# Handing weights over transposed, summing W3·W4 in two parts, and bias rows by way of DRAM

## The edit

The host hands over W1, W2 and W3 transposed, b1 to b3 as 128 x 8 columns, and G1 and G2 already repeated over the 128 partitions. All turns of W3 and W2, the DMA transpositions of W1 and the matmuls that spread G1, G2 and the biases are gone. W34 is summed in two parts, row blocks 0 to 3 and 4 to 7 of the inner index: ScalarE copies the first part out of PSUM in f32 (`keep_w34`), and VectorE adds it to the second (`add_w34`). x tiles 0 and 1 are loaded once row block 5 of both weights has landed, tiles 2 and 3 after row block 7. The bias rows b3·W4 and u are computed as eight columns of 64 one-column matmuls (`cb_col` after step 2, `u_col`), stored to DRAM and read back spread over all partitions. The operations that build the feed-forward weights move from the start to steps 12 to 21 on VectorE.

```diff
 def sync_program(e):
-        e.wait_ge(d_w4b, 16)
         for k in range(4):
+            e.wait_ge(d_w34[5 if k < 2 else 7], 32)
             e.dma_start(xg[k], x_d[rows(k), :]).then_inc(d_xg[k], 16)
...
 def gpsimd_program(e):
+        for j in range(8):
+            load_rows(W3T, w3_d, j, 1, d_w34[j])
+            load_rows(W4raw, w4_d, j, 1, d_w34[j])
...
 def vector_program(e):
+        def add_w34(m, h):
+            e.wait_ge(s_w34m, 16 + 8 * h + m + 1)
+            if m == 0:
+                e.wait_ge(s_w34p, 8 * h + 8)
+            e.tensor_add(W34[:, m, 512 * h:512 * (h + 1)], part[h][:, m, :], fbank[m]
+                         ).then_inc(s_w34e, 1)
...
+        for m in range(8):
+            add_w34(m, 0)
         stats(0)
         stats(1)
+        add_w34(0, 1)
         shift(0)
+        add_w34(1, 1)
+        shift(1)
+        for m in range(2, 6):
+            add_w34(m, 1)
+        evict_group(("xn", 0))
+        add_w34(6, 1)
+        add_w34(7, 1)
         stats(2)
-        shift(1)
-        evict_group(("xn", 0))
         shift(2)
         stats(3)
         for k in range(NT):
             step(k)
...
-            if 10 <= k < 17:
-                weight_op(2 * k - 13)
-                weight_op(2 * k - 12)
-            elif 17 <= k < 24:
-                weight_op(k + 4)
+            if 12 <= k < 21:
+                for n in range(3 * k - 36, 3 * k - 33):
+                    weight_op(n)
+            elif k == 21:
+                weight_op(27)
...
 def scalar_program(e):
+        def keep_w34(m, h):
+            e.wait_ge(s_w34m, 8 * h + m + 1)
+            e.activation(part[h][:, m, :], fbank[m], AF.Identity).then_inc(s_w34p, 1)
...
+        for h in range(2):
+            for m in range(8):
+                keep_w34(m, h)
         ln_rstd(0)
         ln_rstd(1)
+        evict_group(("xn", 1))
         ln_rstd(2)
         ln_rstd(3)
...
 def tensor_program(e):
+        def fold34(q, h):
+            def mac(m, j):
+                return e.matmul(fbank[m], W3T[:, j, rows(m)], W4half[h][:, j, :],
+                                start=(j == 4 * q), stop=(j == 4 * q + 3))
+            def free(m):
+                n = 16 * q + 8 * h + m
+                if 8 <= n < 24:
+                    e.wait_ge(s_w34p, n - 7)
+                elif n >= 24:
+                    e.wait_ge(s_w34e, n - 23)
+            for j in (4 * q, 4 * q + 1):
+                if h == 0:
+                    e.wait_ge(d_w34[j], 32)
+                    for m in range(8):
+                        if j == 4 * q:
+                            free(m)
+                        mac(m, j)
+            if h == 0:
+                e.wait_ge(d_w34[4 * q + 2], 32)
+                e.wait_ge(d_w34[4 * q + 3], 32)
+            for m in range(8):
+                if h == 1:
+                    free(m)
+                    mac(m, 4 * q)
+                    mac(m, 4 * q + 1)
+                mac(m, 4 * q + 2)
+                mac(m, 4 * q + 3).then_inc(s_w34m, 1)
+        fold34(0, 0)
+        fold34(0, 1)
+        fold34(1, 0)
+        fold34(1, 1)
+        turn(("xn", 0))
+        turn(("xn", 1))
...
-        def u_row():
-            for h in range(2):
-                e.wait_ge(s_ae, 15 + h)
+        def u_col():
+            e.wait_ge(s_ae, 15)
+            for m in range(8):
                 for j in range(8):
-                    mm = e.matmul(bank[2 + h], b2rep[:, j, :],
-                                  W1T[:, j, h * 512:(h + 1) * 512],
+                    mm = e.matmul(bank[2][:, m:m + 1], W1T[:, j, rows(m)], b2c[:, j:j + 1],
                                   start=(j == 0), stop=(j == 7))
```

More of the change, by code:

```diff
@@ L36, in build_nc @@
     x_d = nc.dram_tensor("x", [T, D], F32, kind="ExternalInput").ap()
[L37 to L42, removed]
+    w1_d = nc.dram_tensor("W1T", [D, D], F32, kind="ExternalInput").ap()
+    w2_d = nc.dram_tensor("W2T", [D, D], F32, kind="ExternalInput").ap()
+    w3_d = nc.dram_tensor("W3T", [D, D], F32, kind="ExternalInput").ap()
     w4_d = nc.dram_tensor("W4", [D, D], F32, kind="ExternalInput").ap()
+    b1_d = nc.dram_tensor("b1", [128, 8], F32, kind="ExternalInput").ap()
+    b2_d = nc.dram_tensor("b2", [128, 8], F32, kind="ExternalInput").ap()
+    b3_d = nc.dram_tensor("b3", [128, 8], F32, kind="ExternalInput").ap()
     b4_d = nc.dram_tensor("b4", [D], F32, kind="ExternalInput").ap()
[L45 to L48, removed]
+    g1r_d = nc.dram_tensor("G1R", [128, 512], F32, kind="ExternalInput").ap()
+    g2r_d = nc.dram_tensor("G2R", [128, 64], F32, kind="ExternalInput").ap()
+    g1i_d = nc.dram_tensor("G1I", [128, 512], F32, kind="ExternalInput").ap()
+    g2i_d = nc.dram_tensor("G2I", [128, 64], F32, kind="ExternalInput").ap()
     br_d = nc.dram_tensor("brl", [512], F32, kind="ExternalInput").ap()
@@ L55, in build_nc @@
     q_d = nc.dram_tensor("q_scratch", [NGRP, 128, 4096], BF16, kind="Internal").ap()
+    cb_d = nc.dram_tensor("cb_scratch", [D], F32, kind="Internal").ap()
+    u_d = nc.dram_tensor("u_scratch", [D], F32, kind="Internal").ap()
     es = ExitStack()
@@ L79, in build_nc @@
     XS2 = E(nc.sbuf_tensor("XS2", [128, 4, 128], BF16))
-    b1c = E(nc.sbuf_tensor("b1c", [128, 8], BF16))
+    bc = E(nc.sbuf_tensor("bc", [128, 3, 8], BF16))
+    rowc = E(nc.sbuf_tensor("rowc", [128, 2, 8], F32))
     cc = E(nc.sbuf_tensor("cc", [128, 9], F32))
@@ L118, in build_nc @@
     bias_in = y[:, 1, :]
-    W3raw = V[:, 8:16, :]
+    W3T = V[:, 8:16, :]
     W4raw = V[:, 16:24, :]
-    W2raw = V[:, 24:32, :]
     W2T = XT[:, :, 3072:4096]
-    W1raw = A
     W1T = V[:, 24:32, :]
-    W3T = XT[:, :, 3072:4096]
     W4half = [W4raw[:, :, 0:512], W4raw[:, :, 512:1024]]
@@ L134, in build_nc @@
     aflat = A.rearrange("p a n -> p (a n)").bitcast(F32)
[L135 to L138, removed]
     g1x = [Wf[:, :, 1024 + 256 * ri:1280 + 256 * ri].bitcast(F32)
@@ L143, in build_nc @@
            for ri in range(2)]
[L144 to L147, removed]
+    bcol = cb[:, 0:24]
+    b1c, b2c, b3c = bc[:, 0, :], bc[:, 1, :], bc[:, 2, :]
+    part = [aflat.rearrange("p (m n) -> p m n", m=8),
+            V[:, 0:8, :].bitcast(F32)]
     gtf = gtflat.bitcast(F32)
@@ L150, in build_nc @@
                   .rearrange("p (q b e) -> p q b e", q=2, b=32) for v in range(2)]
-    rep = ub.bitcast(BF16).rearrange("p (s j n) -> p s j n", s=2, j=8)
-    b2rep = rep[:, 0]
-    b3rep = rep[:, 1]
+    b2rep = ub[:, 0:512].bitcast(BF16).rearrange("p (j n) -> p j n", j=8)
     ring = E(nc.psum_tensor("ring", [128, 2048], F32))
@@ L165, in build_nc @@
     b21, b22 = V[:, 16:32, 0:512], V[:, 16:32, 512:1024]
[L167 to L171, removed]
+    fbank = [bank[0], bank[1], obank[2], obank[3], obank[0], obank[1], bank[2], bank[3]]
     def sem(name):
         return E(nc.semaphore(name))
-    s_gtp, s_w3tp, s_w34m = sem("gtp"), sem("w3tp"), sem("w34m")
-    s_xtp, s_vmm, s_w2tp = sem("xtp"), sem("vmm"), sem("w2tp")
-    s_cm, s_am, s_ubm = sem("cm"), sem("am"), sem("ubm")
+    s_w34m, s_xtp, s_vmm, s_cbm = sem("w34m"), sem("xtp"), sem("vmm"), sem("cbm")
+    s_cm, s_am, s_um = sem("cm"), sem("am"), sem("um")
     s_gmm, s_smm, s_vp = sem("gmm"), sem("smm"), sem("vp")
@@ L182, in build_nc @@
     s_pt = [sem("pt0"), sem("pt1")]
-    s_idf, s_g1e, s_rep, s_cbe = sem("idf"), sem("g1e"), sem("rep"), sem("cbe")
+    s_rep, s_cbe, s_cbv = sem("rep"), sem("cbe"), sem("cbv")
     s_wdv = sem("wdv")
     s_bns, s_bna, s_vep, s_nmr = sem("bns"), sem("bna"), sem("vep"), sem("nmr")
-    s_c, s_ub, s_su, s_c2 = sem("c"), sem("ub"), sem("su"), sem("c2")
+    s_c, s_uc, s_su, s_c2 = sem("c"), sem("uc"), sem("su"), sem("c2")
     s_rraw, s_rrow = sem("rraw"), sem("rrow")
@@ L195, in build_nc @@
     s_ye, s_yf, s_yh = sem("ye"), sem("yf"), sem("yh")
-    s_g2e, s_g1x, s_g2x = sem("g2e"), sem("g1x"), sem("g2x")
-    s_ln, s_rstd, s_w34e = sem("ln"), sem("rstd"), sem("w34e")
+    s_ln, s_rstd = sem("ln"), sem("rstd")
+    s_w34p, s_w34e = sem("w34p"), sem("w34e")
     s_vev, s_ae, s_gev, s_exp, s_f = sem("vev"), sem("ae"), sem("gev"), sem("exp"), sem("f")
@@ L202, in build_nc @@
     s_xs, s_t1, s_t4 = sem("xs"), sem("t1"), sem("t4")
-    d_g1 = [sem("d_g1r"), sem("d_g1i")]
-    d_g2, d_bb, d_bc = sem("d_g2"), sem("d_bb"), sem("d_bc")
-    d_w1t = [sem(f"d_w1t{k}") for k in range(4)]
[L207 to L211, removed]
+    d_g, d_bb, d_bc = sem("d_g"), sem("d_bb"), sem("d_bc")
+    d_w34 = [sem(f"d_w34{k}") for k in range(8)]
+    d_cbs, d_cbl = sem("d_cbs"), sem("d_cbl")
+    d_us, d_ul = sem("d_us"), sem("d_ul")
+    d_w2t = [sem(f"d_w2t{k}") for k in range(4)]
+    d_w1t = [sem(f"d_w1t{k}") for k in range(4)]
     d_xg = [sem(f"d_xg{k}") for k in range(4)]
@@ L221, in step_groups @@
     def step_groups(k):
[L222 to L226, removed]
+        return [("xn", k + 2)] if k + 2 < NPE else []
+    groups = [("xn", 0), ("xn", 1)] + [g for k in range(NT) for g in step_groups(k)]
     seq = {g: q for q, g in enumerate(groups)}
```

(259 more changed lines are left out.)

## What the kernel has to compute

```python
xn = layernorm(x)                                   # x: (8, 4096, 1024), f32
Q, K, V = xn @ W1 + b1, xn @ W2 + b2, xn @ W3 + b3  # W: (1024, 1024)
attn = softmax(Q @ K.T / 32) @ V @ W4 + b4
W_real = einsum('abcd,cefg->abefdg', G1_R, G2_R).reshape(512, 512)   # W_imag alike
xr, xi = split(xn, 2)
ffn = concat([xr @ W_real.T - xi @ W_imag.T + bias_real,
              xr @ W_imag.T + xi @ W_real.T + bias_imag])
out = x + attn + ffn
```

## Where the time went without the edit

| | us |
|---|---|
| median of 3 runs (1236.03 to 1236.06) | 1236.04 |
| the profiled execution: its own time | 1236.01 |
| its span on the slowest core (8 cores: 1229.9 to 1234.5) | 1234.5 |
| TensorE matmuls busy | 1215.0 (98%) |
| VectorE busy | 701.2 (57%) |
| ScalarE busy | 273.4 (22%) |
| GpSimd busy | 177.8 (14%) |

### One profiled run, no edit

The page is one execution under the profiler, slowest core; times in us unless marked ns, Lnnn a source line. Parts: engine busy times, 40 slices in busy tenths (PEclk is TensorE's granted clock), DMA queues, the critical chain, the costliest instruction groups (busy, mean ns, idle before and its releaser), DMA issues.

```text
span 1234.5 us, 16974 instructions; the slowest of 8 cores (1229.9 to 1234.5 us)
## 1 busy us (share of the span) xinstructions
PE 1215.0 (98%) x5822; PEld 557.9 (45%) x5822; DVE 701.2 (57%) x1239; ACT 273.4 (22%) x499; POOL 177.8 (14%) x125
## 2 busy tenths in 40 slices
PE   7999999999999999999999999999999999999998
PEld 4454444444444444444444444444444444444443
DVE  4458460878787775454544545455454554645553
ACT  3453333122122221121111211212112112121120
POOL 2332124666662100000000000000000000000000
PEclk9999999999999999999999999999999999999999
DMA  9899674476664544242442424424254342533433
GB/s 137 201 245 232 148 149 139 165 218 220 215 225 144 146 93 112 43 120 61 111 111 61 120 53 118 111 60 120 44 128 99 73 119 44 128 83 88 112 81 90
DMA packets 202324, 153.21 MB, mean 124 GB/s; under 512 B 170984, under 2 KB 173056, under 8 KB 201216
## 3 DMA queue, kind: packets, MB, share of 16 engines
q1 hardware_dynamic: 195424, 135.32, 43.3%
q0 software_dynamic: 5456, 8.39, 4.6%
q10 hardware_dynamic: 1360, 8.41, 1.9%
HBM read 76.60 MB, written 41.94 MB: 96 GB/s over the span
## 4 chain that ended last, share of the span: by engine, by line
PE 91%; DMA 4%; DVE 4%; issue 1%; POOL 0%; SPq 0%; ACT 0%; DVEq 0%; POOLq 0%; ACTq 0%
PE ring L1109 36%; PE po L1156 18%; PE pf L1156 13%; PE pf L927 4%; PE po L927 4%; PE ring L945 4%; PE ring L1036 2%; DMA y<-x 2%; DVE T L580 1%; PE po L1064 1%; PE pf L1070 1%; DMA T<-x 1%; PE po L1057 1%; PE po L997 1%; PE pf L945 1%; DMA V<-W 1%
## 5 line engine op out<-in xcount | busy, mean ns | idle before, releaser
L1109 PE MATMUL ring<-XT,gq 128*128 128x512 bf16 x2048 | 452.5, 379 | 0.0
L632 DVE TENSOR_REDUCE mx<-ring 128x1 f32<-128x512 f32 x256 | 176.2, 690 | 239.6 <-PE ring L1109 239.4
L1109 PEld LDWEIGHTS ring<-XT,gq 128*128 128x128 bf16 x2048 | 200.4, 98 | 241.6
L892 ACT ACTIVATE Et<-ring,ngm 128x1024 bf16<-128x1024 f32 x128 | 141.5, 1110 | 629.6 <-DVE ngm L645 618.7
L1156 PE MATMUL po<-T,PT 128*128 128x512 bf16 x512 | 119.7, 383 | 2.1 <-DVE PT L681 2.1
L1156 PE MATMUL pf<-V,PT 128*128 128x512 bf16 x512 | 115.7, 379 | 0.0
L1156 PE MATMUL po<-V,PT 128*128 128x512 bf16 x512 | 115.6, 379 | 0.0
L945 PE MATMUL ring<-XT,T 128*128 128x512 bf16 x448 | 101.4, 379 | 0.0
L1156 PEld LDWEIGHTS po<-T,PT 128*128 128x128 bf16 x512 | 50.5, 99 | 64.0 <-issue 4.7
L1156 PEld LDWEIGHTS po<-V,PT 128*128 128x128 bf16 x512 | 50.1, 98 | 60.4
L1156 PEld LDWEIGHTS pf<-V,PT 128*128 128x128 bf16 x512 | 50.1, 98 | 60.4
(11 more groups left out here) (129 smaller groups left out, 1008.6 us busy)
## 6 DMA issues: line engine op xcount, KB each, us to landing
T<-x SPq DMA_DIRECT2D x30, 512.0 KB, 5.4
y<-y_scratch SPq DMA_DIRECT2D x30, 512.0 KB, 4.6
out<-y SPq DMA_DIRECT2D x30, 512.0 KB, 3.8
y<-x SPq DMA_DIRECT2D x26, 512.0 KB, 5.3
y_scratch<-y SPq DMA_DIRECT2D x18, 512.0 KB, 3.8
gq<-q_scratch SPq DMA_DIRECT2D x32, 256.0 KB, 3.1
q_scratch<-PT ACTq DMA_DIRECT2D x7, 1024.0 KB, 7.9
y_scratch<-T SPq DMA_DIRECT2D x14, 512.0 KB, 3.5
```

Source lines behind the costliest of these rows:

```text
L632: e.reduce_max(mx8[:, b:b + 1], bank[b % 4], axis=AX.X).then_inc(s_smx, 1)
L892: e.activation(Et[:, a:a + 1024], ring[:, 1024 * v:1024 * (v + 1)], AF.Exp, bias=ngm[:, h:h + 1], scale=SCALE, accum_out=r4[:, t % 2, 2 * ...
L1109: mm = e.matmul(bank[b], gq[:, t % 2, c, :], XT[:, c, tb * 512:(tb + 1) * 512], start=(c == 0), stop=(c == 7))
```

## On the chip

The edit cost 3.3% of the run time.

The changed kernel takes 1276.9 us at the median, the kernel before 1236.05 us beside it: a ratio of 1.0329 (95% interval 1.0305 to 1.0352).

What follows compares the result with a forecast made beforehand. TensorE was taken to bound the kernel, except for the weight stream of the first 32 us and the LayerNorm chain before V. 4.1 us lost against 3.7 saved made practically nothing: 1236.4 us, range 1232.6 to 1239.6.

Steps and rivals of the forecast that it cites:

- 4.1 us lost ahead of the V stage: Start of the kernel: V was to begin at about 54.6 us instead of 50.48, 4.1 us later.
- net about 3.7 us saved on the binding engine: TensorE behind the V start: eight W2 turns leave (3.5 us), the u row shrinks, a bias column comes; about 3.7 us saved.
- priced the bias rows by their matmuls alone: TensorE: the u row goes from 3.45 us to 64 one-column matmuls at 1.6; the new bias column adds another 1.6.
- weights landing near 34.5 us: Start: last W3 and W4 row blocks land near 34.5 us, previously near 31.5, because x tiles 0 and 1 enter meanwhile.
- 20.1 us of VectorE work: From weight landing to V: VectorE sets the pace with adds and stats; with first matmuls, waits, apply and turn, 20.1 us.

## Looking back

### Why the prediction was wrong

The prediction said 1236.4 us: about 4.1 us lost ahead of the V stage against 3.7 us saved behind it. Measured were 1276.9 us.

**The main cause of the loss is the way in which the two bias columns go to DRAM: 1024 pieces of 4 bytes for each.** Three runs show it. With the same 4 KB stored as 128 pieces of 32 bytes, and nothing else altered, the kernel took 1237.4 and 1237.9 us, and its cores a median of 1232.8 us where the unaltered change beside it had 1259.3 to 1260.0: 27 us a core. Two such stores put into the kernel before, with nobody reading them, made it 1271.5 and 1268.6 instead of 1238 us; that kernel has neither the changed order of loads nor the reading back of the rows, so the loss needs neither. And around the stores (17.2 and 12.5 us to landing) the DMA transpositions of x took 16.5 and 9.7 us at the median instead of 4.5, so that TensorE, which had x tiles a few steps ahead, ran dry.

On a core at full clock the stops and what follows them make up the loss. Core 0 of the changed kernel stopped for 10.18 and 6.53 us, and the tile behind each stop ran at the lower granted clock, in 6.1 instead of 3.62 us. That is 21.7 us of the 22.4 us by which it took longer from the first V tile to the first long block of scores work than core 0 did with the larger pieces (163.0 against 140.6 us). The changed kernel first, then the larger pieces:

```profile
56.00 6.11 PE L890 MATMUL pf<-T,XT 128*128 128x512 bf16 x16
...
100.30 6.12 PE L890 MATMUL pf<-T,XT 128*128 128x512 bf16 x16 [10.18 <-DMA XT<-Et]
...
202.68 6.13 PE L890 MATMUL pf<-T,XT 128*128 128x512 bf16 x16 [6.53 <-DMA XT<-Et]
...
219.01 13.98 PE L908 MATMUL ring<-XT,T 128*128 128x512 bf16 x64
```

```profile
55.60 5.72 PE L888 MATMUL pf<-T,XT 128*128 128x512 bf16 x15 [0.22 <-issue]
...
196.17 13.98 PE L906 MATMUL ring<-XT,T 128*128 128x512 bf16 x62
```

The timeline of the sync engine's DMA issues in the changed kernel, on its slowest core (start us, us), shows where the hold-up becomes a stop. The column left at 71.0 us and landed at 88.2; the second transposition of an x tile, begun at 82.92, was 13.28 us in its issue, and the next x load, which stands behind it, left at 96.26:

```profile
79.80 1.50 SPq L254 DMA_TRANSPOSE XT<-Et  x1
...
82.92 13.28 SPq L254 DMA_TRANSPOSE XT<-Et  x1
96.26 0.57 SPq L256 DMA_DIRECT2D T<-x  x1
```

The Trainium skill (DMA: Bandwidth & Descriptors, Rules for kernel authors) says that a strided last dimension becomes one descriptor for each element and is better rearranged to be contiguous. The trace agrees: the scalar queue moved 1064 packets from 65 to 100 us, mostly the store. The same page (Specifications) gives 512 B as the least size for full rate. The 32-byte pieces are far below it too and cost nothing that could be measured, so a size below 512 B is not by itself what cost the time; whether it was the number of pieces or the 4 bytes of each is not separated. How the pieces slow the other queues is not shown either. Their own packets filled 3.6% of the engines' time from 75 to 100 us, and on the slowest core 1018 of them are recorded between 76 and 80 us. Yet from 80 to 92 us all queues together moved 0.25 MB, against 2.97 MB with the larger pieces and 3.17 MB in the kernel before. The changed kernel from 75 to 100 us, then from 80 to 92 us; the larger pieces from 80 to 92 us:

```profile
q10 hardware_dynamic: 1064, 0.10, 3.6%
...
DMA packets 111, 0.25 MB, mean 21 GB/s; under 512 B 11, under 2 KB 11, under 8 KB 111
```

```profile
DMA packets 3886, 2.97 MB, mean 248 GB/s; under 512 B 3241, under 2 KB 3241, under 8 KB 3885
```

**The step that failed** is the sum's "net about 3.7 us saved on the binding engine", which the prediction called certain. It priced the bias rows by their matmuls alone and gave their way through DRAM no term, although the change says that the columns are stored and read back. In its place the runs showed a loss of some 27 us a core. The prediction also took for granted that nothing behind the start of V waits for a transfer, although in the kernel before the DMA engines were at least 90% busy in 34 of 40 slices from 75 to 110 us.

**The start was right, in part by luck.** V was to start at 54.6 us, by weights landing near 34.5 us and 20.1 us of VectorE work behind them. Measured on the slowest core: the first add of the two parts at 34.95 us, V at 54.73. But the weights had landed by 33.4 us, when the sync engine, which waits for them, issued x tile 2. VectorE's first add waited for TensorE, which worked through its matmuls from 18.68 to 44.7 us without a pause. So the later landing that was forecast did not set the start; the VectorE work was right: 19.7 us of it were to lie between the first add and V, and 19.8 were measured.

```profile
33.39 0.33 SPq L244 DMA_DIRECT2D y<-x  x1
...
34.95 1.28 DVE L488 TENSOR_TENSOR T<-T,ring 128x512 bf16<-128x512 f32 x2 [26.01 <-PE ring L919]
```

One term was missing: TensorE idles 5.84 us ahead of the turn of x tile 2, the granted clock falls to 0.50, the lower of its two levels, and the first tile pays for it. With the larger pieces, on a core where that tile took 5.72 instead of 3.61 us, that is 2.1 us.

**The saving was right too, where the stores don't hide it.** With the larger pieces the first V tile started at 55.60 us on core 0 and the first long block of scores work at 196.17, 140.57 us apart; in the kernel before it was 50.48 to 192.76 us on its slowest core, 142.28.

```profile
192.76 13.98 PE L945 MATMUL ring<-XT,T 128*128 128x512 bf16 x64
```

Over all cores it was 139.7 to 141.4 us with the larger pieces, 142.3 to 143.2 before. Of the 3.8 us saved on core 0 (1.7, and the 2.1 that the slow first tile took back), 3.7 were forecast. So without the 4-byte pieces the change is what the sum said, about nothing: 1237.4 and 1237.9 us against 1234.8 to 1238.2.

**The rest of the 41 us**, some 15 us, could not be tied to one part of the change. In the profiled execution cores 2 and 3, two of a die's four, kept a granted clock of 0.81 from about 62 to 216 us, except in the first stop and the tile behind it. From 120 to 140 us, core 2 and then core 0 of the same execution (clock third from the end, TensorE's matmuls in brackets):

```profile
120.00:140.00 20.00, 19.82 (x76) 8.27 (x76) 15.54 (x24) 6.05 (x11) 3.60 (x3) 0.81 0.47 120
```

```profile
120.00:140.00 20.00, 20.00 (x95) 9.02 (x93) 18.37 (x26) 7.33 (x15) 3.60 (x3) 1.00 0.63 154
```

These cores ended at 1272.3 and 1274.7 us, the other six at 1255.1 to 1259.8, so some 15 us of the measured time hang on them. The other two measured executions had such cores too, one pair and two pairs, at 1272.0 to 1275.4 us. When the same kernel ran again, two of three executions had no such core and took 1262.8 and 1267.1 us. The lower clock set in at 62 us, ahead of the first store (71.0 us) and some 8 us behind the restart of TensorE after its pause at the start. With that pause filled by idle matmuls, on top of the larger pieces, no core of the one profile showed it, but neither did any in the profile without them. In further executions pairs of cores with a mean clock of 0.964 to 0.973 turned up in the kernel before with the two idle stores, which has no such pause but two stops, and in the change with the larger pieces, which has the pause but no stops; in 15 executions of the kernel before, which has neither, there was none. So a pause of TensorE of either kind may invite it; that is not shown.

### What to carry to other kernels

Look at the pieces of a transfer before its bytes: two stores of 4 KB in 1024 pieces of 4 bytes cost far more than all the matmuls that the change took away. They did so by what they held up in the other queues, not by a wait for them: on seven cores ScalarE did wait for the first column to land (up to 6 us, on core 4), but the idle stores in the kernel before, for which no engine waits in these steps, cost as much. When a column has to become a row, choose which numbers lie together on a partition (here 8 neighbours) so that the store is one piece a partition. Picking them by weights read in steps of 8 was not free here: that kernel took 1243.8 and 1247.4 us, against 1237.4 and 1237.9 with the numbers left in the wrong order. And when an engine is bound at 98%, look for what feeds it a few steps ahead: a change that adds a transfer there needs a term in the sum even if nobody waits for that transfer.

### What was not expected of the hardware

- Two idle stores of 4 KB in 4-byte pieces cost 33 us in the kernel before, with TensorE stopped 17.1 and 12.5 us for x transpositions; one of them was 19.26 us in its issue on the sync engine, where 1.24 us is usual.
- In the changed kernel the DMA engines of the slowest core moved 0.25 MB from 80 to 92 us, a twelfth of what they moved there without the 4-byte pieces, after nearly all of the pieces were on record.
- 64 one-column matmuls took 1.75 us with weights that lie side by side and 3.96 us with weights in steps of 8 elements, 27 against 62 ns each; behind the slow ones the granted clock fell to 0.50 for about 3 us, behind the fast ones it stayed at 1.00.
- The granted clock has a value between its two levels, 0.81, and it can hold for two of a die's four cores alone: cores 2 and 3 had it where cores 0 and 1 had 1.00.
